# Latent heads of an attention block on eight cores: the row maxima from pairs of 64-row products, with two shared pairs of banks

## The chip, the cores and the metric

The kernel runs on all 8 cores of one Trainium2 chip. Each core takes one half of one of the four sequences and runs the same program; no core talks to another. The metric is the device time of the slowest core, in microseconds. Before the change it is 284.31 us, the median of 3 runs (284.03 to 284.9).

## The reference, cut to what matters

The block is a latent attention over 1024 tokens (8 heads), followed by two layers of windowed attention with a feed-forward part. The change touches the latent attention alone:

```python
c_q = h_t @ W_DQ + b_DQ;  c_kv = h_t @ W_DKV + b_DKV
q = concat(c_q @ W_UQ + b_UQ, c_q @ W_QR + b_QR)      # per head 128 + 32
k = concat(c_kv @ W_UK + b_UK, h_t @ W_KR + b_KR)     # per head 128 + 32 (the last 32 shared)
scores = einsum('bhsd,bhtd->bhst', q, k) / sqrt(160)
attn = softmax(scores, axis=-1)                       # over 1024 keys
o = einsum('bhst,bhtd->bhsd', attn, v)
out = o.reshape(b, s, H * 128) @ W_O + b_O            # then gated and added to x
```

The key weights are absorbed into the query, so that a score is a product over 64 numbers (32 latent, 32 rotary) that all heads share on the side of the keys.

## The kernel before, in words

A core has 580 query rows (5 tiles of 116, `T` and `NT`) and 1024 keys (8 tiles of 128, `KT`). Queries and keys are kept in 16 bits as a high part and a rest. `k1` holds the 64 rows of the high part of the keys and under them the 64 rows of the rest; `q1` holds the high part of the query twice, so one product over 128 rows gives high query times the whole key. `k2` and `q2` add the rest of the query and, in one more row, the negative of the row maximum.

Per head (`u`) the stages are these. `query`: the query of the head into a bank (L615), copied out by ScalarE (ACT) as `q1` (L741) and by VectorE (DVE) as `q2` (L793). `max`: ten products of 116 queries by 512 keys (L625), each into one of three banks `m0` to `m2`; `reduce`: DVE takes the maximum of each (L799, half a row of keys), and `join` takes the smaller of the two negated halves (L803). `rows`: five small products turn the maxima into a row (L636), which ACT places in `q2` (`place`, L764, L765). `score`: ten chunks, eight of one key tile by 464 queries and two of four key tiles by the other 116, each by two products into `s0` or `s1` (L654, L655); `exp` by ACT (L758). `weigh`: per key tile four products side by side, each into 32 output columns of the array (L665); GpSimd (POOL) adds the weights of tiles to `sums` (L952), and `sum` multiplies these by ones, again four side by side (L678). `invert` and `divide` on DVE (L808, L816) end the head; after four heads `output` (L696) and `add`.

The order is written out by hand. `HEAD_AT`, `STACK_AT` and `OTHER_AT` give each stage of each head a number; `head_order` sorts by it, and each engine goes through its own stages in that one order. The numbers set the order alone; what an engine waits for is said by semaphores. A bank of the class `Bank` counts its uses: `wait_free` waits until all readers of the use before are done. Before the change `bank_q` is such a bank, shared by `query`, `rows` and `output`, and the three `m` banks are counted by `max_free`.

Ahead of the heads `latent_keys` makes keys and queries, behind them `local_layers` runs the two windowed layers (scores there by L1237: 64 rows by 64 columns of the array, four such products side by side).

Of the kernel before, what the change touches and what calls it, by code (L numbers as in the profile page):

```python
# [91 lines left out]
class Bank:  # L92
# [3 lines left out]
    def __init__(self, ctx, nc, g, name):  # L96
        self.data = ctx.enter_context(nc.psum_tensor(name, [P, BANK], F32))
# [3 lines left out]
    def use(self, key, readers):  # L101
        self.turns[key] = (self.uses + 1, self.released, self.released + readers)
        self.uses, self.released = self.uses + 1, self.released + readers
# [5 lines left out]
    def wait_full(self, eng, key):  # L109

        eng.wait_ge(self.full, self.turns[key][0])
# [12 lines left out]
def latent_keys(nc, g):  # L124


    with ExitStack() as ctx:
# [146 lines left out]
        def _(act):  # L274
# [124 lines left out]
    query=((0.00, 2.60),  # L399
        (6.87, 16.31),  # L400
        (18.07, 25.07),
        (28.59, 33.60),
        (38.99, 44.00),
        (49.39, 54.40),
        (59.79, 64.80),
        (71.29, 76.30)),
    query_hi=((0.41, 3.09),
        (7.28, 16.77),
        (18.74, 25.52),
        (29.00, 33.88),  # L410
        (39.40, 44.28),
        (49.80, 54.68),
        (60.20, 65.08),
        (71.70, 76.58)),
    query_lo=((1.00, 3.69),
        (8.84, 17.29),
        (19.62, 26.02),
        (29.59, 34.28),
        (39.99, 44.68),
        (50.39, 55.08),  # L420
        (60.79, 65.48),
        (72.29, 76.98)),
    max=((1.08, 1.73, 2.39, 3.54, 4.64, 6.66, 7.95, 8.38, 8.90, 10.85),
# [7 lines left out]
    reduce=((1.60, 2.32, 3.04, 5.08, 7.13, 8.19, 9.44, 10.37, 11.22, 11.93),  # L431
# [7 lines left out]
    join=((12.65,),  # L439
        (20.94,),  # L440
        (28.42,),
        (39.55,),
        (49.95,),
        (60.35,),
        (71.52,),
        (82.25,)),
    rows=((13.05,),
        (21.36,),
        (30.36,),
# [1262 lines left out]
```

## Time and profile before

| | |
|---|---|
| median of 3 runs | 284.31 us (284.03 to 284.9) |
| profiled execution | 284.05 us |
| its span, slowest core (core 3) | 282.3 us (all cores: 279.1 to 282.3) |
| TensorE (PE) busy | 246.0 us, 87% |
| VectorE (DVE) busy | 194.6 us, 69% |
| ScalarE (ACT), GpSimd (POOL) busy | 170.9 us, 61% each |

The span runs from the first to the last instruction of the core; the profiled execution took 284.05 us, 1.75 us more than its span. The page comes from one execution. A busy PE is one that has a matmul in flight: matmuls overlap, and each is given with its whole latency, so that the distance between the starts of two of them tells what one costs, and the chain of waits counts them by that distance.

In the trace `keys` ends at about 22 us, the heads run from 21 to 126 us and the windowed layers from there to the end.

### The profile page before, as it was taken

What the parts mean: (1) busy time and instruction counts of PE and PEld (TensorE: products, weight loads), DVE (VectorE), ACT (ScalarE), POOL (GpSimd) and SP (SyncE); (2) the same over time, 40 slices, a digit from 0 to 9 for tenths busy, and PEclk for the clock granted to TensorE, in tenths of its full rate; (3) what the DMA queues carried; (4) which work ended last, traced back from release to release, by engine and by line L of the source; (5) the groups of instructions that cost most, each with busy time, mean ns of one, the idle gap of its engine ahead of it and who ended that gap; (6) DMA issues with size and microseconds to landing.
All of it is one profiled execution on the core that took longest, in us unless ns stands there. A gap on an engine that the chain in (4) does not pass through costs nothing.

```text
span 282.3 us, 6774 instructions; the slowest of 8 cores (279.1 to 282.3 us)
## 1 busy us (share of the span) xinstructions
PE 246.0 (87%) x2475; PEld 161.6 (57%) x2475; DVE 194.6 (69%) x463; ACT 170.9 (61%) x456; POOL 170.9 (61%) x178
## 2 busy tenths in 40 slices
PE   8779699999999999986985887897989898977993
PEld 8547254554555654473663455764766664756882
DVE  3639869789889793368867866577568777855322
ACT  2464167567566567504556586868768779856640
POOL 8000749698998988505466797758158678564200
PEclk9889879999999999999899999999999999997999
DMA  6896000000000000000110011100101100300001
GB/s 160 192 331 230 0 2 1 2 2 1 2 2 0 3 3 2 0 2 0 39 37 0 3 38 39 38 2 0 39 1 41 35 4 0 77 8 0 3 0 37
DMA packets 4256, 9.76 MB, mean 35 GB/s; under 512 B 880, under 2 KB 1808, under 8 KB 3968
## 3 DMA queue, kind: packets, MB, share of 16 engines
q1 hardware_dynamic: 4224, 9.33, 12.6%
q8 instruction: 20, 0.33, 0.4%
q14 instruction: 12, 0.10, 0.1%
HBM read 6.41 MB, written 0.29 MB: 24 GB/s over the span
## 4 chain that ended last, share of the span: by engine, by line
PE 63%; DVE 13%; ACT 13%; issue 7%; DMA 1%; POOL 0%; ACTq 0%; DVEq 0%
PE bank_o L665 7%; PE bank_a L1207 7%; PE bank_s L654 7%; PE bank_m L625 6%; PE bank_s L655 6%; ACT local_probs L1368 3%; PE bank_ol L1260 3%; PE bank_f L1296 3%; PE bank_sc L1237 3%; PE bank_f L1306 2%; DVE max_part L799 2%; PE bank_a L1269 2%; PE bank_o L678 2%; PE bank_p L1246 2%; PE bank_t L1222 2%
## 5 line engine op out<-in xcount | busy, mean ns | idle before, releaser
L758 ACT ACTIVATE probs<-bank_s 128x464 f32<-128x464 f32 x80 | 42.9, 557 | 17.8 <-PE bank_s L655 13.8
L799 DVE TENSOR_REDUCE max_part<-bank_m 116x1 f32<-116x512 f32 x80 | 51.0, 675 | 2.2 <-PE bank_m L625 1.8
L952 POOL TENSOR_TENSOR sums<-sums,probs 128x580 f32<-128x580 f32 x28 | 39.6, 1414 | 4.3 <-ACT probs L758 0.5
L1540 POOL TENSOR_TENSOR local_rot_sin<-local_qk,rope_l 128x256 f32<-128x256 f32 x40 | 29.4, 759 | 20.0 <-ACT local_qk L1337 20.0
L1207 PE MATMUL bank_a<-ffn,rows_hT 128*128 128x512 f32 x60 | 31.9, 625 | 6.2 <-DVE local_rot L1425 4.1
L1368 ACT ACTIVATE local_probs<-bank_sc,local_neg_max 128x128 f32<-128x128 f32 x80 | 28.2, 369 | 14.5 <-DVE local_neg_max L1461 14.5
L1555 POOL TENSOR_TENSOR local_probs<-local_probs,local_rsum 128x512 f32<-128x512 f32 x20 | 21.4, 1070 | 21.4 <-DVE local_rsum L1466 21.4
L625 PE MATMUL bank_m<-k,q 128*116 128x512 f16 x80 | 32.2, 409 | 2.3 <-DVE max_part L799 1.9
L654 PE MATMUL bank_s<-q,k 128*128 128x116 f16 (+1 forms) x128 | 32.6, 297 | 0.3 <-ACT probs L758 0.3
L655 PE MATMUL bank_s<-q,k 128*128 128x116 f16 (+1 forms) x128 | 32.2, 293 | 0.0
L952 POOL TENSOR_TENSOR sums<-probs 128x580 f32<-128x580 f32 x16 | 22.6, 1414 | 9.7 <-ACT probs L758 8.5
L1546 POOL TENSOR_TENSOR local_rot<-local_rot,local_rot_sin 128x512 f32<-128x512 f32 x20 | 25.3, 1270 | 0.7 <-DVE local_rot L1425 0.3
L665 PE MATMUL bank_o<-probs,val 128*32 128x145 f32 x512 | 24.1, 295 | 0.0
L654 PEld LDWEIGHTS bank_s<-q,k 128*128 128x128 f16 x128 | 12.8, 102 | 13.1 <-issue 6.7
L665 PEld LDWEIGHTS bank_o<-probs,val 128*32 128x32 f32 x512 | 12.2, 109 | 11.8 <-issue 6.0
L1551 POOL TENSOR_TENSOR local_rot<-local_rot,local_rinv 128x512 f32<-128x512 f32 x10 | 11.3, 1130 | 11.7 <-DVE local_rinv L1444 11.3
L625 PEld LDWEIGHTS bank_m<-k,q 128*116 128x116 f16 x80 | 10.9, 138 | 11.5 <-issue 4.6
L1461 DVE TENSOR_REDUCE local_neg_max<-bank_sc 128x4 f32<-128x512 f32 x20 | 13.4, 685 | 5.9 <-PE bank_sc L1237 5.8
L1471 DVE COPY local_pT<-bank_p 128x512 f32<-128x512 f32 x20 | 13.6, 681 | 4.9 <-PE bank_p L1246 4.9
L1368 ACT ACTIVATION_READ_ACCUMULATOR local_probs<-bank_sc,local_neg_max 128x1 f32 x80 | 16.7, 209 | 0.0
L1222 PE MATMUL bank_t<-early,local_rot 128*128 128x128 f32 x80 | 12.8, 284 | 4.1 <-DVE local_rot L1449 3.3
L1425 DVE TENSOR_TENSOR local_rot<-bank_a,rope_l 128x512 f32<-128x512 f32 x20 | 13.8, 688 | 3.0 <-ACT local_sq L1338 2.8
(207 smaller groups left out, 548.4 us busy)
## 6 DMA issues: line engine op xcount, KB each, us to landing
ffn<-in_ffn SPq DMA_DIRECT2D x2, 1668.0 KB, 17.3
v_mix<-v_now SPq DMA_DIRECT2D x20, 128.0 KB, 2.3
mla_vo<-in_mla_vo SPq DMA_DIRECT2D x1, 644.0 KB, 7.6
rope<-in_rope SPq DMA_DIRECT2D x1, 640.0 KB, 19.9
early<-in_early SPq DMA_DIRECT2D x1, 322.0 KB, 5.1
x<-in_x_own SPq DMA_DIRECT2D x1, 320.0 KB, 3.5
mla_qk<-in_mla_qk SPq DMA_DIRECT2D x1, 260.0 KB, 6.4
wmod<-in_wmod SPq DMA_DIRECT2D x1, 256.0 KB, 6.3
```

The source lines that it names most:

```text
L625: pe.matmul(bank_m[(u * MAXIMA + i) % NMB][0:T, :], q1[:, u % NQB, t * T:(t + 1) * T], g.k1[:, j * BANK:(j + 1) * BANK], start=True, stop= ...
L654: pe.matmul(out, g.k1[:, t * P:(t + 1) * P], q1[:, u % NQB, cols], start=True, stop=False)
L655: mm = pe.matmul(out, g.k2[:, t * P:(t + 1) * P], q2[:, u % NQB, cols], start=False, stop=True)
L665: mm = pe.matmul(bank_o[u % NOB][DC * j:DC * (j + 1), o_part], g.val[:, t, :], probs[:, t, j * QQ:(j + 1) * QQ], start=(t == 0), stop=(t = ...
L758: act.activation(out, of, ACT.Exp).then_inc(exp_done, 1)
L799: dve.tensor_reduce(max_part[0:T, u % 2, t, j:j + 1], bank_m[(u * MAXIMA + i) % NMB][0:T, :], AX.X, ALU.max, negate=True).then_inc(max_fre ...
L952: pool.tensor_tensor(sums[:, u % 2, n, :], before, probs[:, t, :], ALU.add).then_inc(sum_step, 1)
L1207: pe.matmul(bank.data[:, :], hT[:, t.l, t.own], wqkv(t.l)[:, columns * INNER:(columns + 1) * INNER], start=True, stop=True).then_inc(bank. ...
L1368: ex = act.activation(probs[:, t.two, h, p, :], bank.data[:, p * P:(p + 1) * P], ACT.Exp, bias=neg_max[:, t.two, h, p:p + 1], accum_out=su ...
L1540: pool.tensor_tensor(rot_sin[:, t.two, i, :, to], qk[:, t.two, i, :, of], g.rope_l[:, t.l, t.t:t.t + 1, 2 + i, to].to_broadcast([P, LH, ha ...
L1546: pool.tensor_tensor(flat(rot[:, t.two, i]), flat(rot[:, t.two, i]), flat(rot_sin[:, t.two, i]), ALU.add).then_inc(added_done[i], 1)
L1555: pool.tensor_tensor(probs[:, t.two, h], probs[:, t.two, h], rsum[:, t.two, h, :, None].to_broadcast([P, PAIRS, P]), ALU.mult).then_inc(p_ ...
```

## The change

The maximum pass is done otherwise. For each query tile of 116 there are two products over 64 rows: the high query by the high part of the first 512 keys (rows 0 to 63 of the array), and by that of the other 512 keys (rows 64 to 127), which a new tile `k3` holds in its lower 64 rows. They go to two neighbouring banks, and one maximum over 1024 columns takes both; `join` is gone. The maximum is thereby of the product with the high part of the key alone (the row that is subtracted need not be the exact maximum: the same row is in numerator and denominator).

The four banks `bank_q`, `m0`, `m1`, `m2` become two pairs of neighbouring banks, `pair0` and `pair1`. `query` (now both parts in one use), `max`, `rows` and `output` take them in turn, in the order in which the stages stand. The sums of heads 1 to 3 come in three parts instead of two: tile 7 is multiplied by ones directly, and POOL adds one tile less. The products for the bias stand in one stage, in `s0` behind those for the values. The table of the order is new throughout; the banks of the windowed layers are allocated in another order, to lie on the new ones.

The core of the diff (of the table of the order, two lines of each side):

```diff
 def keys():            # ACT
-    for j in range(2):
-        act.wait_ge(k_mm, j + 1)
-        act.activation(g.k1[:, j * BANK:(j + 1) * BANK], bank_k[j][:, :], ACT.Identity, bias=ec("bkv")).then_inc(k_hi, 1)
+    act.wait_ge(k_mm, 1)
+    act.activation(g.k1[:, 0:BANK], bank_k[0][:, :], ACT.Identity, bias=ec("bkv")).then_inc(k_hi, 1)
+    act.wait_ge(k_mm, 2)
+    act.activation(g.k3[LAT:P, :], bank_k[1][LAT:P, :], ACT.Identity, bias=ec("bkv")[LAT:P, :]).then_inc(g.k3_done, 1)
+    act.activation(g.k1[:, BANK:S], bank_k[1][:, :], ACT.Identity, bias=ec("bkv")).then_inc(k_hi, 1)
...
-    max=((1.08, 1.73, 2.39, 3.54, 4.64, 6.66, 7.95, 8.38, 8.90, 10.85),
-        (12.63, 13.33, 13.76, 14.18, 14.88, 15.49, 16.10, 16.77, 17.38, 18.27),
+    max=((-13.27, -3.31, -3.30, -3.29, 2.68), (9.15, 9.65, 10.80, 11.96, 14.02), (18.72, 19.12, 20.73, 21.05, 23.35), (25.06, 28.03, 28.77, 29.77, 32.60), (37.55, 38.69, 38.92, 41.53, 41.83), (46.81, 46.82, 49.09, 49.66, 52.23), (57.36, 57.80, 61.82, 62.13, 64.66), (69.29, 69.59, 70.65, 71.76, 72.81)),
...
-SUMS = [(range(0, REST), range(REST, KT))] * (H - 1) + [(range(0, 2), range(2, 4), *(range(t, t + 1) for t in range(4, KT)))]
-MAXIMA = 2 * NT
-NSB, NMB, NOB = 2, 3, 2
+SUMS = [(range(0, REST), range(REST, KT))] + [(range(0, REST), range(REST, KT - 1), range(KT - 1, KT))] * 3 + [(range(0, REST), range(REST, KT))] * 3 + [(range(0, 2), range(2, 4), *(range(t, t + 1) for t in range(4, KT)))]
+NSB, NOB = 2, 2
...
-        bank_q = Bank(ctx, nc, g, "bank_q")
-        m0, s1, s0, m2, o0, m1, o1 = (ctx.enter_context(nc.psum_tensor(f"bank_{n}", [P, BANK], F32)) for n in ("m0", "s1", "s0", "m2", "o0", "m1", "o1"))
-        bank_m, bank_s, bank_o = (m0, m1, m2), (s0, s1), (o0, o1)
+        bank = lambda n: ctx.enter_context(nc.psum_tensor(f"bank_{n}", [P, BANK], F32))
+        s1 = bank("s1")
+        pair0 = Bank(ctx, nc, g, "pair0", S)
+        s0, o0, o1 = bank("s0"), bank("o0"), bank("o1")
+        pair1 = Bank(ctx, nc, g, "pair1", S)
+        pairs, pair_of = (pair0, pair1), {}
+        bank_s, bank_o = (s0, s1), (o0, o1)
...
         for name, which in stages_in_order:
-            if name in ("query", "output", "rows") and not (name == "output" and which[0] == LAST and which[1] > 0):
-                bank_q.use((name, *which), 1)
+            if name in ("query", "max", "rows", "output") and not (name == "output" and which[0] == LAST and which[1] > 0):
+                key = (name, *which)
+                pair_of[key] = pairs[len(pair_of) % 2]
+                pair_of[key].use(key, *((2, 2) if name == "query" else (1,)))
...
-            def max_scores(u, i):
-                t, j = i // 2, i % 2
+            def max_scores(u, t):
+                pair = pair_of["max", u, t]
                 pe.wait_ge(q_hi, QUERY_TURN[u, t // 4])
-                if u == 0 and i < 2:
-                    pe.wait_ge(g.k_lo, i + 1)
-                if u == 0 and i == 2:
-                    pe.wait_ge(g.k2_done, 1)
-                wait(pe, max_free, u * MAXIMA + i - NMB + 1)
-                pe.matmul(bank_m[(u * MAXIMA + i) % NMB][0:T, :], q1[:, u % NQB, t * T:(t + 1) * T], g.k1[:, j * BANK:(j + 1) * BANK],
-                          start=True, stop=True).then_inc(max_mm, 1)
+                if u == 0 and t == 0:
+                    pe.wait_ge(g.k3_done, 1)
+                    pe.wait_ge(g.cq_lo, 2)
+                pair.wait_free(pe, ("max", u, t))
+                of = q1[:, u % NQB, t * T:(t + 1) * T]
+                pe.matmul(pair.data[0:T, 0:BANK], of[0:LAT, :], g.k1[0:LAT, 0:BANK], start=True, stop=True)
+                pe.matmul(pair.data[0:T, BANK:S], of[LAT:P, :], g.k3[LAT:P, :], start=True, stop=True).then_inc(pair.full, 1)
...
-            def maximum(u, i):
-                t, j = i // 2, i % 2
-                dve.wait_ge(max_mm, u * MAXIMA + i + 1)
-                dve.tensor_reduce(max_part[0:T, u % 2, t, j:j + 1], bank_m[(u * MAXIMA + i) % NMB][0:T, :], AX.X, ALU.max, negate=True).then_inc(max_free, 1)
-
-            def join_maxima(u):
-                dve.wait_ge(max_free, (u + 1) * MAXIMA)
-                dve.tensor_reduce(neg_max[0:T, u % 2, :], max_part[0:T, u % 2, :, :], AX.X, ALU.min).then_inc(max_done, 1)
+            def maximum(u, t):
+                pair = pair_of["max", u, t]
+                pair.wait_full(dve, ("max", u, t))
+                dve.tensor_reduce(neg_max[0:T, u % 2, t:t + 1], pair.data[0:T, :], AX.X, ALU.max, negate=True).then_inc(pair.free, 1)
...
         def _(pe):             # scores: what the first chunk of head 0 waits for
+                    pe.wait_ge(bias_done, 1)
                     pe.wait_ge(g.filled, g.fills)
                     pe.wait_ge(wov_ev, 1)
                     pe.wait_ge(mod_ev, 1)
-                    pe.wait_ge(gate_step, 1)
```

What this does to the order shows in three places. On PE in the middle of the heads before the change (chunks of head 4 between maxima of head 5; the names behind the line are output bank and operands, and x4 stands for the four products side by side), each maximum is one product among the scores:

```order
L625 MATMUL bank_m1<-k1,q1 116x512
L665 MATMUL bank_o1<-probs,val 32x145 x4
L654 MATMUL bank_s0<-q1,k1 128x464
L655 MATMUL bank_s0<-q2,k2 128x464
L625 MATMUL bank_m2<-k1,q1 116x512
L654 MATMUL bank_s1<-q1,k1 128x464
L655 MATMUL bank_s1<-q2,k2 128x464
L625 MATMUL bank_m0<-k1,q1 116x512
```

On PE at about the same place after it (chunks of head 4, maxima of head 5):

```order
L593 MATMUL bank_o1<-probs,val 32x145 x8
L606 MATMUL bank_o1<-sums,ones 32x145 x4
L582 MATMUL bank_s0<-q1,k1 128x464
L583 MATMUL bank_s0<-q2,k2 128x464
L582 MATMUL bank_s1<-q1,k1 128x464
L583 MATMUL bank_s1<-q2,k2 128x464
L550 MATMUL pair0<-k1,q1 116x512
L551 MATMUL pair0<-k3,q1 116x512
L550 MATMUL pair1<-k1,q1 116x512
L551 MATMUL pair1<-k3,q1 116x512
```

Scores, maxima and weighings stand in longer runs of their kind; a maximum is two rows that fill one pair, and two pairs may follow each other.

On PE at the end of head 7 before the change (the last scores of the latent attention):

```order
L654 MATMUL bank_s0<-q1,k1 128x464
L655 MATMUL bank_s0<-q2,k2 128x464
L665 MATMUL bank_o1<-probs,val 32x145 x4
L654 MATMUL bank_s1<-q1,k1 128x464
L655 MATMUL bank_s1<-q2,k2 128x464
L665 MATMUL bank_o1<-probs,val 32x145 x20
L678 MATMUL bank_o1<-sums,ones 32x145 x8
L678 MATMUL bank_o1<-probs,ones 32x145 x16
```

The same end after it:

```order
L593 MATMUL bank_o1<-probs,val 32x145 x4
L582 MATMUL bank_s0<-q1,k1 128x464
L583 MATMUL bank_s0<-q2,k2 128x464
L582 MATMUL bank_s1<-q1,k1 128x464
L583 MATMUL bank_s1<-q2,k2 128x464
L593 MATMUL bank_o1<-probs,val 32x145 x16
L606 MATMUL bank_o1<-sums,ones 32x145 x8
L606 MATMUL bank_o1<-probs,ones 32x145 x16
```

Scores go two by two there, and the weighings wait for their turn in larger blocks.

On DVE in head 0 before the change (`m0` to `m2` are halves of maxima, `val` and `out_bias` additions that are done once, the `q2` row the query of head 1), other work stands between the last maxima:

```order
L799 TENSOR_REDUCE max_part<-bank_m1 116x1
L872 TENSOR_TENSOR val<-bank_o0,early 128x256
L799 TENSOR_REDUCE max_part<-bank_m2 116x1
L793 SCALAR_TENSOR_TENSOR q2<-bank_q,bq,q1 64x464
L799 TENSOR_REDUCE max_part<-bank_m0 116x1
L877 TENSOR_TENSOR out_bias<-bank_o1,brow 128x128
```

After it, the last two maxima of head 0 (the first two rows) come ahead of that work:

```order
L731 TENSOR_REDUCE neg_max<-pair0 116x1
L731 TENSOR_REDUCE neg_max<-pair1 116x1
L725 SCALAR_TENSOR_TENSOR q2<-pair0,bq,q1 64x464
L725 SCALAR_TENSOR_TENSOR q2<-pair0,bq,q1 64x116
L807 TENSOR_TENSOR out_bias<-bank_s0,brow 128x128
L801 TENSOR_TENSOR val<-bank_o0,early 128x256
```

## Rows read from the trace of the kernel before

**Rows 1.** The page: span, and PE's busy time, share and instructions.

```profile
span 282.3 us, 6774 instructions; the slowest of 8 cores (279.1 to 282.3 us)
PE 246.0 (87%) x2475; PEld 161.6 (57%) x2475; DVE 194.6 (69%) x463; ACT 170.9 (61%) x456; POOL 170.9 (61%) x178
```

**Rows 2.** Windows: stretch, its length, busy us per engine, granted PE clock, DMA.

```profile
21.00:33.50 12.50, 9.22 (x72) 6.66 (x73) 12.12 (x30) 3.59 (x8) 4.72 (x10) 0.97 0.40 134
33.50:107.20 73.70, 73.70 (x847) 39.70 (x849) 62.07 (x117) 46.12 (x93) 61.03 (x49) 0.96 0.01 2
104.90:121.30 16.40, 16.12 (x279) 8.47 (x278) 5.83 (x13) 8.93 (x17) 10.67 (x8) 1.00 0.01 2
61.39:72.05 10.66, 10.66 (x133) 5.58 (x137) 9.31 (x19) 7.00 (x14) 9.62 (x7) 1.00 0.01 2
72.05:82.70 10.65, 10.65 (x133) 5.56 (x137) 9.40 (x20) 7.00 (x14) 9.93 (x9) 1.00 0.01 3
34.00:39.40 5.40, 5.40 (x22) 2.81 (x22) 3.28 (x6) 2.63 (x6) 0.08 (x1) 0.50 0.00 0
```

**Rows 3.** Chain of waits in the heads: start us, share of the chain in us, what.

```profile
54.80 0.20 PE bank_s L654
54.99 0.20 PE bank_s L655
55.19 0.22 PE bank_m L625
55.40 0.39 PE bank_o L665 x8
55.79 0.30 PE bank_s L654
56.09 0.20 PE bank_s L655
...
61.39 0.88 PE bank_o L665 x24
```

**Rows 4.** Chain of waits in the windowed layers, products in halves of the array.

```profile
160.98 1.11 PE bank_ol L1260 x32
...
188.96 0.43 PE bank_sc L1231 x2
189.39 1.03 PE bank_sc L1237 x32
190.42 0.59 PE bank_p L1246 x4
...
261.84 0.44 PE bank_p L1246 x4
```

**Rows 5.** Groups of instructions: line, engine, names, shapes, count, busy us, mean ns.

```profile
L799 DVE TENSOR_REDUCE max_part<-bank_m 116x1 f32<-116x512 f32 x80 | 51.0, 675 | 2.2 <-PE bank_m L625 1.8
...
L793 DVE SCALAR_TENSOR_TENSOR q<-bank_q,bq,q 64x464 f16<-64x464 f32 x8 | 5.5, 692 | 6.2 <-ACT q L741 6.1
...
L793 DVE SCALAR_TENSOR_TENSOR q<-bank_q,bq,q 64x116 f16<-64x116 f32 x8 | 2.6, 330 | 1.8 <-ACT q L741 1.5
...
L803 DVE TENSOR_REDUCE neg_max<-max_part 116x5 f16<-116x10 f32 x8 | 1.3, 166 | 0.3
...
L328 ACT ACTIVATE k<-bank_k,early 64x512 f16<-64x512 f32 x2 | 1.2, 674 | 0.0
```

**Rows 6.** Timeline of DVE in head 0: start us, duration, line, shapes, idle before.

```profile
23.37 1.88 DVE L799 TENSOR_REDUCE max_part<-bank_m 116x1 f32<-116x512 f32 x3
...
28.89 0.41 DVE L872 TENSOR_TENSOR val<-bank_o,early 128x256 f32<-128x256 f32 x1
...
29.82 0.68 DVE L793 SCALAR_TENSOR_TENSOR q<-bank_q,bq,q 64x464 f16<-64x464 f32 x1
```

**Rows 7.** Timeline of PE: first row of maxima, last maximum, last sum.

```profile
33.47 0.54 PE L636 MATMUL bank_q<-ident_h,neg_max 116*1 116x116 f16 x5 [0.91 <-DVE neg_max L803]
...
104.69 0.38 PE L625 MATMUL bank_m<-k,q 128*116 128x512 f16 x1
...
120.17 1.17 PE L678 MATMUL bank_o<-probs,ones 128*32 128x145 f32 x32
```

More of the change, by code:

```diff
@@ L92, with __init__, use, wait_full @@
 class Bank:
-    def __init__(self, ctx, nc, g, name):
-        self.data = ctx.enter_context(nc.psum_tensor(name, [P, BANK], F32))
+    def __init__(self, ctx, nc, g, name, width=BANK):
+        self.data = ctx.enter_context(nc.psum_tensor(name, [P, width], F32))
         self.full, self.free = g.sem(f"{name}_full"), g.sem(f"{name}_free")
         self.uses, self.released, self.turns = 0, 0, {}
-    def use(self, key, readers):
+    def use(self, key, readers, parts=1):
         self.turns[key] = (self.uses + 1, self.released, self.released + readers)
-        self.uses, self.released = self.uses + 1, self.released + readers
+        self.uses, self.released = self.uses + parts, self.released + readers
     def wait_free(self, pe, key):
         wait(pe, self.free, self.turns[key][1])
-    def wait_full(self, eng, key):
-        eng.wait_ge(self.full, self.turns[key][0])
+    def wait_full(self, eng, key, part=0):
+        eng.wait_ge(self.full, self.turns[key][0] + part)
     def wait_read(self, eng, key, but=0):
@@ new lines @@
+    invert=((23.77,), (33.21,), (42.44,), (52.14,), (67.44,), (79.22,), (86.46,), (108.18,)),
+    divide=((29.53,), (37.42,), (48.68,), (54.83,), (68.49,), (82.27,), (93.27,), (109.69,)))
+STACK_AT = dict(
+    output=((57.49, 59.89), (95.38, 98.09, 102.60)),
+    add=((62.16, 63.06), (100.89, 101.69, 119.49)))
+OTHER_AT = dict(
+    absorb1=-23.07,
+    bias_add=7.07,
+    rows0=-3.32,
+    values=5.28,
+    values_out=7.38,
+    absorb0=-18.47,
+    absorb_out=2.89,
+    rows1=-8.12,
+    rows_out=1.85,
+    gate0=-28.22,
+    gate1=-25.12,
+    bias=-14.90)
@@ L528, in head_order @@
             for i, at in enumerate(times):
-                if name in ("join", "rows", "place", "invert", "divide"):
+                if name in ("query", "rows", "place", "invert", "divide"):
                     put(at, name, u)
@@ L610, in _, with queries @@
         def _(pe):
[L611 removed]
+            def queries(u):
+                pair = pair_of["query", u]
                 if u == 0:
                     pe.wait_ge(g.wq_lo, 4)
[L614 to L626 removed]
+                pair.wait_free(pe, ("query", u))
+                for j in range(2):
+                    pe.matmul(pair.data[:, j * BANK:j * BANK + width(j)], g.wq[:, u, :], g.cq[:, QSPLIT[j]], start=True, stop=True).then_inc(pair.full, 1)
@@ L628, in max_rows @@
             def max_rows(u):
-                pe.wait_ge(max_done, u + 1)
+                pair = pair_of["rows", u]
+                last = {pair_of["max", u, t]: t for t in range(NT)}
+                for of, t in last.items():
+                    of.wait_read(pe, ("max", u, t))
                 if u == 0:
                     pe.wait_ge(ident_set, 1)
-                bank_q.wait_free(pe, ("rows", u))
+                pair.wait_free(pe, ("rows", u))
                 for t in range(NT):
                     row = LAT + 32 * (t // 4)
-                    mm = pe.matmul(bank_q.data[row:row + 1, (t % 4) * T:(t % 4 + 1) * T], neg_max[0:T, u % 2, t:t + 1], ident_h[0:T, 0:T],
+                    mm = pe.matmul(pair.data[row:row + 1, (t % 4) * T:(t % 4 + 1) * T], neg_max[0:T, u % 2, t:t + 1], ident_h[0:T, 0:T],
@@ L696, in output @@
                         mm = pe.matmul(bank[rows, n * D:(n + 1) * D], o_stack[:, stack, queries_of], g.wov[:, stack, :], start=True, stop=True)
-                mm.then_inc(last_mm if last else bank_q.full, 1)
+                mm.then_inc(last_mm if last else pair_of["output", stack, i].full, 1)
             def modulation_rows(parts):
@@ L739, in query_hi @@
             def query_hi(u, j):
-                bank_q.wait_full(act, ("query", u, j))
-                act.activation(q1[:, u % NQB, QSPLIT[j]], bank_q.data[:, 0:width(j)], ACT.Identity, bias=g.bq[:, u:u + 1]).then_inc(q_hi, 1)
+                pair = pair_of["query", u]
+                pair.wait_full(act, ("query", u), j)
+                act.activation(q1[:, u % NQB, QSPLIT[j]], pair.data[:, j * BANK:j * BANK + width(j)], ACT.Identity, bias=g.bq[:, u:u + 1]).then_inc(q_hi, 1)
             def exps(u, c):
@@ L837, in rows_of @@
                 if i == 0:
-                    bank_q.wait_read(dve, ("output", LAST, 0))
+                    pair_of["output", LAST, 0].wait_read(dve, ("output", LAST, 0))
                 else:
```

153 lines of the change are left out of this document (44 added, 109 removed), and 34 rows, old and new, of tables (exp, max, reduce, score).

## The prediction

> **What bounds the kernel now.** I read the page's head first. PE is busy for 87% of the span, DVE for 69%, ACT and POOL for 61% each [rows 1]. These are averages over three stages, so the windows come next. In the heads, from the first row of maxima at 33.5 us to 107.2, PE is busy for all of 73.70 us, DVE for 62.07, POOL for 61.03, ACT for 46.12 [rows 2]. A busy PE can be one that merely has latency in flight, so the chain of waits decides: there one PE instruction stands behind another with nothing between (0.20, 0.20, 0.22, 0.39, 0.30, ...) [rows 3]. One head lasts 10.66 us; its PE is full, DVE has 9.31 us, POOL 9.62, ACT 7.00, and the next head reads the same [rows 2]. PE sets the pace, and POOL and DVE lie about 1 us below it. Before 33.5 us it is otherwise: from 21 us on DVE is busy for 12.12 of 12.50 us while PE is for 9.22 [rows 2], so DVE, with the maxima of head 0, sets when the row product at 33.47 can start [rows 7]. Behind the last maximum (104.69) PE works on alone to the last sum, which ends at 121.34 [rows 7]; 16.12 of 16.40 us are busy [rows 2].
>
> So the sum has three pieces: DVE up to the first rows, PE from there to the last maximum, PE from there to the last sum. The windowed layers follow.
>
> **Prices on PE.** A product of 512 columns costs 0.22 us, one of 464 costs 0.20 [rows 3]; I take 0.215 for a maximum. Two groups of weighing (x8) cost 0.39, six (x24) cost 0.88, so one group is (0.88 - 0.39)/4 = 0.1225 for four products of one key tile's half, 0.245 for a key tile (x8), and 0.39 - 0.245 = 0.145 is the entrance. The score behind it takes 0.30 where the others take 0.20 [rows 3], so the return is 0.10. An excursion of the array into narrow columns and back costs 0.245, a change of shape 0.1225. That is the price which the new order pays more often and the new maxima pay for the first time.
>
> How two products in the two halves of the rows run is not in the heads before. The nearest rows are in the windowed layers. There 32 products of 64 rows by 64 columns take 1.03 us, 0.032 each; the four full ones behind them take 0.44/4 = 0.11 each where nothing has to be left. That is 3.4 side by side. Products in halves of the columns alone take 1.11/32 = 0.035, where half of 0.11 would be 0.055: 1.6 side by side [rows 4]. The rows' halves thus bring the other 3.4/1.6 = 2.1: they run beside each other, and a pair costs what one product costs, 0.215. Leaving such a shape costs 0.59 - 0.44 = 0.15 [rows 4]; so a change lies between 0.10 and 0.15, and I keep 0.1225, the mean of the narrow excursion.
>
> **Up to the first rows.** ACT makes one more copy of 512 keys ahead of the first query: +0.67 [rows 5]. On DVE ten maxima of 0.64 (1.88/3, back to back [rows 6]) and the join of 0.17 [rows 5] give way to five of 1024 columns. That width isn't in the trace. From below: the slope of DVE in another operation, (0.692 - 0.330)/(464 - 116) = 1.04 ns a column [rows 5], gives 0.64 + 512 x 1.04 = 1.17; from above, two maxima as they are, 2 x 0.675 = 1.35 [rows 5]. I take 1.17, as nothing in the row says that a second fixed part is paid. 5 x 1.17 = 5.85 against 6.57: -0.72 (at 1.35: +0.18). The query of head 1 (0.68) and the values (0.41) on DVE [rows 6] go behind the last maximum of head 0: -1.09. Together 0.67 - 0.72 - 1.09 = -1.1.
>
> **From the rows to the last maximum.** The orders give the counts. Single maxima there: 69 before, 35 pairs after: (35 - 69) x 0.215 = -7.3. More weighing and summing is drawn in ahead of the last maximum: 6 key tiles, and 4 sum parts (one is the tail's, three are the new parts of heads 1 to 3): 10 x 0.245 = +2.45. Changes of shape: 74 before, 99 after, +25 x 0.1225 = +3.06. Together -1.8. DVE's head becomes 9.31 - 10 x 0.64 - 0.17 + 5 x 1.17 = 8.59 us (9.5 at the upper bound); both stay under a PE head of about 10.4. POOL's load falls in heads 1 to 3, so PE stays the bound.
>
> The new wait is for the pairs. A maximum in a pair holds it until DVE has read 1024 columns, and the query, the rows and the output take their turn in the same two pairs, where there were three banks and one apart. Behind a maximum that waits on PE stand the scores and weighings of the head before, so ACT and POOL would wait with it. Lower bound: nothing, since between two uses of a pair the order mostly has two to four scores of 0.20 + 0.20 [rows 3] or a weighing, as long as the 1.17 that DVE needs. Upper bound: where two pairs follow each other, the third use waits for a whole maximum, about 1 us a head. I went through heads 3 to 5 with these durations and found nearly no wait; I take 0.1 a head, +0.7 over seven.
>
> **Behind the last maximum.** The same scores lie there as before, but 7 key tiles and sum parts less are left: -7 x 0.245 = -1.72; changes of shape fall from 23 to 16: -7 x 0.1225 = -0.86. Together -2.6 of 16.4 us. That is safe only while the exponentials keep up: ACT has 8.93 of 16.40 us there [rows 2], which leaves room.
>
> **The windowed layers.** Nothing changes but which banks they lie on: 0, with +-1 for which engine reads beside which.
>
> **The sum.** -1.1 - 1.8 + 0.7 - 2.6 = -4.8. The profiled execution took 284.05 us, 1.75 beside its span of 282.3; that gives 279.25. The median of the runs is 0.26 above it: 279.5 us. The clock is a matter of its own: from 34.0 to 39.4 us PE ran at a granted clock of 0.50 [rows 2], the lower of the two levels, 1.2 GHz, right behind the stretch in which PE had 9.22 of 12.50 us to do. At full clock its 5.4 us would be 2.7. The change moves what PE does ahead of it, so it can fall away or double: +-2.6. The likeliest case has 277.5 to 281.7, from the two ends of the pair waits and of the maxima's width with a part of this.
>
> **Rivals.** *First: the halves don't run side by side* in 16 bits with 116 columns out and 512 in. What counts for it: the trace shows it for small 32-bit products in quarters of the array alone. Against: the 3.4 [rows 4] can't come about without it. Price: a second 0.215 for each of 40 pairs, +8.6, about 288. It decides from 4.8/40 = 0.12 us per pair, somewhat more than half a product. This is the slower case. Chance 0.10.
>
> *Second: going into halves of the rows and out costs nearly nothing*, since the columns stay as they are and only the narrow shape empties the array. For it: no row shows that shape by itself; 0.15 [rows 4] mixes rows and columns. Against: in the products that I can see, every change costs its 0.10 to 0.15. Price: some 51 changes by halves of rows go from the sum, -6 on PE. Then DVE and POOL, a microsecond below, take over a part, -4.5 in all: 275. Chance 0.13. The Trainium skill (TensorEngine Tiling (Array Packing), section Tiling Modes) says that a change of the tiling mode drains TensorE, without a price; by that this rival falls, and the row of 0.15 agrees with it, while no run here shows it for halves of rows alone. The same page (section Theoretical Speedup) gives up to two times for a contraction of 64 or less; by that a pair costs what one product did, which is what the rows of the windowed layers say as well.
>
> *Third: the pairs chain PE to DVE.* With two pairs for everything, a pair of maxima, the rows and the next query can each stand behind one DVE read. For it: DVE has 9.31 of 10.66 us [rows 2], and its queue goes through its own stages in order, so a maximum often stands behind something else. Against: the walk above. Price: one wait of 0.7, about half a maximum, per head costs 7 x 0.7 = +5 in place of 0.7: 279.5 + 4.3 = 283.8, no change within a microsecond, and slower by a further us if the sum parts, too, wait for POOL. Chance 0.17.
>
> **How the numbers follow.** Forecast 0.60, no concurrency 0.10, cheap change 0.13, chained pairs 0.17. About 0.3%, 0.85 us, is what a measurement of this kernel can tell from no change. Faster: nearly all of 0.60 and 0.13 = 0.70, and 0.03 of the chained case: 0.73. Same: 0.01 + 0.07 = 0.08. Slower: 0.10 and what is left of the chained case and the clock, 0.19. The range must reach the cheap case's middle, 275, and over the chained one to near the one without concurrency, 286.5.
>
> **What would show it.** The first row product should start at about 32.4 us in place of 33.47. The new maximum should take 1.2 to 1.35 us. The start of a second product of a pair should lie a few ns behind that of the first; if it lies 0.2 behind, the first rival holds. From a score to a pair and on to the next score should be 0.215 + 0.245; if it is 0.25 to 0.3, the second. Idle time of PE ahead of the pairs, ended by DVE, of more than 0.3 us a head would be the third. Last maximum to last sum should be 13.8 us. I would be most wrong if ACT or POOL turned out to be late in the longer runs of one kind, which I only walked through.

## The result and the profile after

The changed kernel takes 280.8 us (median of 4 runs, 280.5 to 282.63), the one before 284.19 in the same runs: 0.9889, 95% interval 0.9844 to 0.9935. It is 3.4 us faster, where 4.8 was forecast. The times given leave out executions in which single cores or a die were slower at a lower clock: three, two and three of four in the runs late tail, gates late, and gates and warm (285.6 to 287.6 us), and one or two in each of five other runs.

The page of the changed kernel, its head (to be read beside [rows 1]):

```profile
span 280.8 us, 6740 instructions; the slowest of 8 cores (275.6 to 280.8 us)
PE 247.5 (88%) x2499; PEld 162.1 (58%) x2499; DVE 192.1 (68%) x415; ACT 170.4 (61%) x457; POOL 166.8 (59%) x175
```

The shares hardly move. The slowest core of this execution says little, as the view of the cores shows (span, mean granted clock):

```profile
core 0: 277.2 us, clock 0.962
...
core 3: 275.6 us, clock 0.962
core 4: 280.8 us, clock 0.932
core 5: 277.4 us, clock 0.962
```

Core 4 lost 4 us ahead of the heads at the lower clock and made this execution the longest of the four (282.63 us). So I compare the two programs by stages and by the median over their eight cores, from the starts of PE's products in each core's timeline (core 0 of the changed kernel here):

```profile
31.20 0.54 PE L564 MATMUL pair<-ident_h,neg_max 116*1 116x116 f16 x5 [0.52 <-DVE neg_max L731]
...
101.00 0.42 PE L551 MATMUL pair<-k,q 64*116 64x512 f16 x1
...
113.45 1.17 PE L606 MATMUL bank_o<-probs,ones 128*32 128x145 f32 x32
```

These are the first row product, the last maximum and the last sum, which for core 3 of the kernel before stand in [rows 7]. The last of the 32 sums starts at 114.33. The medians:

| us, median of 8 cores | before | after | difference | forecast |
|---|---|---|---|---|
| start to first row product | 32.85 | 31.39 | -1.46 | -1.1 |
| from there to the last maximum | 71.07 | 69.80 | -1.27 | -1.1 |
| from there to the last sum | 16.37 | 13.34 | -3.03 | -2.6 |
| from there to the end (windowed layers) | 160.41 | 162.52 | +2.11 | 0 |
| span | 280.61 | 277.31 | -3.30 | -4.8 |

At the last sum the change is 5.8 us ahead (120.24 to 114.46), 1.0 more than forecast. Then 2.1 us are given back in layers that it doesn't touch.

Why, is seen in windows of four microseconds, counted from the last sum; shown are the third to the fifth (in the two ahead of them the two kernels agree as well). Columns are as in [rows 2], the granted clock is the third number from the end. First core 0 before:

```profile
128.04:132.04 4.00, 1.25 (x5) 0.46 (x4) 3.72 (x11) 2.58 (x7) 2.70 (x4) 1.00 0.00 0
132.04:136.04 4.00, 4.00 (x22) 2.61 (x22) 3.62 (x17) 2.25 (x6) 1.44 (x2) 1.00 0.30 65
136.04:140.04 4.00, 4.00 (x17) 2.81 (x17) 3.41 (x8) 1.44 (x4) 2.85 (x3) 0.65 0.02 5
```

The same windows after, core 0:

```profile
122.33:126.33 4.00, 1.25 (x5) 0.46 (x4) 3.72 (x11) 2.58 (x7) 2.70 (x4) 1.00 0.00 0
126.33:130.33 4.00, 4.00 (x12) 2.21 (x11) 3.56 (x16) 1.16 (x4) 1.44 (x2) 0.57 0.21 46
130.33:134.33 4.00, 4.00 (x25) 3.19 (x25) 2.64 (x8) 2.47 (x6) 1.81 (x2) 0.89 0.11 24
```

In the first row, every engine has the same work to a hundredth of a microsecond. Behind it the clock before stays at 1.00 and falls one row later; after the change it falls at once, to the lower of the two levels (0.50, 1.2 GHz), and PE does 12 instructions in place of 22. The clock records of the cores say the rest: at 0.50 core 0 ran from 137.2 to 140.6 and from 150.9 to 154.3 us before, and from 126.6 to 130.0, 133.4 to 136.8 and 252.9 to 256.3 after. (What lies in the last two microseconds of each core isn't counted.)

That the other order of the banks isn't the cause follows from cores of both kernels, and of the experiments on them, whose clock fell at the same places of these layers:

| stretches at 0.50 in the windowed layers | on banks as before | on banks as after |
|---|---|---|
| one, near 254 us | 160.16 (before, core 6) | 160.09 (full rows, core 1) |
| near 133 to 138 and again near 255 | 161.22 (before, core 1) | 161.34 (gates late, core 1) |
| near 133 to 137 and near 147 to 151 | 160.35 (before, core 0) | 160.45 (gates and warm, core 4) |
| none | 158.71 (before with filling, core 5) | 158.73 (full rows, core 0) |

With the same clock the same layers take the same time within 0.12 us. From 158.7 up, the length is a matter of the clock. (The filling, one of the experiments, adds ten records in a gap.)

### The profile page after: what moved, and what is told of

Same layout as the page of the kernel before. It is cut to its first block, busy times and chain, and to the rows that moved or that the text cites. A ratio compares the mean times of both kernels' runs of the same rounds, so it can differ in the third digit from the quotient of the medians.

```text
span 280.8 us, 6740 instructions; the slowest of 8 cores (275.6 to 280.8 us)
## 1 busy us (share of the span) xinstructions
PE 247.5 (88%) x2499; PEld 162.1 (58%) x2499; DVE 192.1 (68%) x415; ACT 170.4 (61%) x457; POOL 166.8 (59%) x175
## 4 chain that ended last, share of the span: by engine, by line
PE 67%; DVE 12%; ACT 12%; issue 6%; DMA 1%; POOL 0%; DVEq 0%; ACTq 0%
PE bank_s L582 8%; PE bank_a L1138 7%; PE bank_o L593 7%; PE bank_s L583 6%; PE pair L550 4%; PE bank_ol L1191 3%; ACT local_probs L1299 3%; PE bank_f L1227 3%; PE bank_sc L1168 3%; PE bank_o L606 2%; PE bank_f L1237 2%; PE bank_p L1177 2%; PE bank_t L1153 2%; PE bank_a L1200 2%; DVE local_rot L1356 1%
## 5 line engine op out<-in xcount | busy, mean ns | idle before, releaser
L731 DVE TENSOR_REDUCE neg_max<-pair 116x1 f16<-116x1024 f32 x40 | 47.4, 1218 | 8.7 <-PE pair L551 8.6
L883 POOL TENSOR_TENSOR sums<-sums,probs 128x580 f32<-128x580 f32 x25 | 35.4, 1415 | 4.4 <-ACT probs L687 1.3
L1138 PE MATMUL bank_a<-ffn,rows_hT 128*128 128x512 f32 x60 | 33.1, 646 | 5.4 <-DVE local_rot L1356 4.1
L582 PE MATMUL bank_s<-q,k 128*128 128x116 f16 (+1 forms) x128 | 32.3, 299 | 0.1
L583 PE MATMUL bank_s<-q,k 128*128 128x116 f16 (+1 forms) x128 | 31.8, 294 | 0.0
L593 PE MATMUL bank_o<-probs,val 128*32 128x145 f32 x512 | 22.7, 293 | 0.0
L582 PEld LDWEIGHTS bank_s<-q,k 128*128 128x128 f16 x128 | 12.3, 99 | 16.9 <-issue 8.5
L1482 POOL TENSOR_TENSOR local_rot<-local_rot,local_rinv 128x512 f32<-128x512 f32 x10 | 11.3, 1131 | 12.6 <-DVE local_rinv L1375 12.3
L550 PE MATMUL pair<-k,q 64*116 64x512 f16 x40 | 16.0, 425 | 2.9 <-DVE neg_max L731 1.7
L593 PEld LDWEIGHTS bank_o<-probs,val 128*32 128x32 f32 x512 | 13.9, 109 | 8.0 <-issue 6.6
L846 POOL TENSOR_SCALAR gain<-ffn 128x64 f32<-128x64 f32 x4 | 1.5, 369 | 25.9 <-DVE mod L821 25.7
L551 PE MATMUL pair<-k,q 64*116 64x512 f16 x40 | 16.2, 428 | 0.0
```

The costliest lines, as they stand in the source:

```text
L550: pe.matmul(pair.data[0:T, 0:BANK], of[0:LAT, :], g.k1[0:LAT, 0:BANK], start=True, stop=True)
L582: pe.matmul(out, g.k1[:, t * P:(t + 1) * P], q1[:, u % NQB, cols], start=True, stop=False)
L583: mm = pe.matmul(out, g.k2[:, t * P:(t + 1) * P], q2[:, u % NQB, cols], start=False, stop=True)
L593: mm = pe.matmul(bank_o[u % NOB][DC * j:DC * (j + 1), o_part], g.val[:, t, :], probs[:, t, j * QQ:(j + 1) * QQ], start=(t == 0), stop=(t = ...
L731: dve.tensor_reduce(neg_max[0:T, u % 2, t:t + 1], pair.data[0:T, :], AX.X, ALU.max, negate=True).then_inc(pair.free, 1)
L883: pool.tensor_tensor(sums[:, u % 2, n, :], before, probs[:, t, :], ALU.add).then_inc(sum_step, 1)
```

## The experiments

**What a pair of row halves costs.** The chain of waits of the changed kernel, core 3, where [rows 3] stood:

```profile
87.09 0.20 PE bank_s L582
87.28 0.20 PE bank_s L583
87.48 0.35 PE pair L550
87.83 0.30 PE bank_s L582
88.14 0.20 PE bank_s L583
88.33 0.35 PE pair L550
88.69 0.63 PE bank_o L606 x16
```

Both products of a pair start within 4 ns of each other, so the second takes no time in the chain. The pair has 0.35 and the score behind it 0.30 in place of 0.20: 0.45 us for an excursion, where the forecast had 0.215 + 0.245 = 0.46. (The timeline puts 0.09 of it ahead of the pair, as a later start, and 0.14 behind the pair's own 0.215.) Two full products of 0.215 would cost 0.43. So the first experiment puts these back in heads 1 to 7:

```diff
+                if u > 0:
+                    for j in range(2):
+                        mm = pe.matmul(pair.data[0:T, j * BANK:(j + 1) * BANK], of, g.k1[:, j * BANK:(j + 1) * BANK], start=True, stop=True)
+                    mm.then_inc(pair.full, 1)
+                    return
```

> The changed kernel, but in heads 1 to 7 each pair of banks is filled by two products over all 128 rows (high query by the whole key, as before the change); head 0 keeps the row halves, and the order, the pairs of banks and the 1024-wide maximum stay. Theory: a lone pair of row halves costs 0.357 + 0.09 us with its change of shape, two full products 2 x 0.215 = 0.43, so the 18 or so lone ones would be 0.016 cheaper each, while the 6 sets of two pairs in a row lose 0.18 each and some 5 pairs beside narrow products 0.1 each: from the first rows to the last maximum +1.3 us (69.8 to about 71), the time +1 to +1.5, about 282. Rival, that running side by side halves the price of a maximum: 35 x 0.215 = +7.5, about 288.

The middle stage took 71.99 us against 69.80: +2.2, more than the +1.3 of the theory and far from the +7.5 of the rival. The time was 283.19 us (0.9961 of before, 0.9936 to 0.9987), but it is no evidence on the pairs: in the profiled execution (281.48) the windowed layers took 160.1 in place of 162.5, and the median core ended at 277.15, as in the changed kernel (277.31). In its timeline two pairs of full products behind each other take 57.30 - 56.43 = 0.87 us, 0.435 a pair:

```profile
56.43 1.03 PE L552 MATMUL pair<-k,q 128*116 128x512 f16 x4
57.30 0.36 PE L587 MATMUL bank_s<-q,k 128*128 128x464 f16 x1
...
59.05 0.64 PE L552 MATMUL pair<-k,q 128*116 128x512 f16 x2
59.53 0.36 PE L587 MATMUL bank_s<-q,k 128*128 128x464 f16 x1
```

In the chain of the changed kernel, two pairs of halves behind each other between scores:

```profile
67.11 0.35 PE pair L550
67.47 0.00 PE pair L551
67.47 0.21 PE pair L550
67.68 0.00 PE pair L551
67.68 0.30 PE bank_s L582
```

That is 0.35 + 0.21, and 0.10 that the score behind takes more, 0.66 us in place of 0.87. The one pair of full products behind a narrow sum (at 59.05) takes 0.48 to the next score; a pair of halves at the same place takes 0.35 (56.69 to 57.04 on core 0).

Over all 35 pairs, running side by side is worth 2.2/35 = 0.06 us a pair here, since a lone pair pays for the change of shape what it saves on the stream. It also tells what in the change pays. From the first row product to the last sum the median core takes 87.44 us before, 85.18 with full rows and 83.14 after the change: 2.0 of these 4.3 us are the halves', and 2.3 come with what the run with full rows keeps, the new order, the shared pairs and the wide maximum (head 0 keeps its halves in that run). The other half of the question is what a pair costs when the two can't run together:

```diff
-                act.activation(g.k3[LAT:P, :], bank_k[1][LAT:P, :], ACT.Identity, bias=ec("bkv")[LAT:P, :]).then_inc(g.k3_done, 1)
+                act.activation(g.k3[0:LAT, :], bank_k[1][0:LAT, :], ACT.Identity, bias=ec("bkv")[0:LAT, :]).then_inc(g.k3_done, 1)
...
-                pe.matmul(pair.data[0:T, BANK:S], of[LAT:P, :], g.k3[LAT:P, :], start=True, stop=True).then_inc(pair.full, 1)
+                pe.matmul(pair.data[0:T, BANK:S], of[0:LAT, :], g.k3[0:LAT, :], start=True, stop=True).then_inc(pair.full, 1)
```

> The changed kernel with both products of a pair in the upper half of the rows (the new key tile holds its rows there), so that they can't run side by side; all else is the same. Theory: the pair costs a second 0.215 us, 35 times between the first rows and the last maximum: +7.5 (69.8 to 77.3), and the start, where VectorE sets the end, hardly changes; about 288. Rival, that starts 3 ns apart in the trace hide that one of the two waits inside: no change.

The second product now starts 0.26 us behind the first, and the next score 0.31 behind that:

```profile
55.61 0.42 PE L550 MATMUL pair<-k,q 64*116 64x512 f16 x1
55.87 0.38 PE L551 MATMUL pair<-k,q 64*116 64x512 f16 x1
56.18 0.37 PE L582 MATMUL bank_s<-q,k 128*128 128x464 f16 x1
```

The middle stage took 77.4 us on cores whose clock fell as in the changed kernel: +7.6 for an expected +7.5. The time, 293.47, is 5.5 above what I wrote: on half of the cores the low clock in the heads lasted 3.4 us longer (78.8), and the windowed layers took 162 to 168.6. With the two products one behind the other the change would have been slower by 3%; that was the first rival, and it is out.

**The third sum part.**

```diff
-SUMS = [(range(0, REST), range(REST, KT))] + [(range(0, REST), range(REST, KT - 1), range(KT - 1, KT))] * 3 + [(range(0, REST), range(REST, KT))] * 3 + [(range(0, 2), range(2, 4), *(range(t, t + 1) for t in range(4, KT)))]
+SUMS = [(range(0, REST), range(REST, KT))] + [(range(0, REST), range(REST, KT - 1), range(KT - 1, KT))] * 0 + [(range(0, REST), range(REST, KT))] * 3 + [(range(0, REST), range(REST, KT))] * 3 + [(range(0, 2), range(2, 4), *(range(t, t + 1) for t in range(4, KT)))]
```

(The stages of the parts that fall away go from the table of the order too.)

> The changed kernel with the sums of heads 1 to 3 in two parts again, POOL adding one more tile in each. Theory: PE saves three groups and some of their changes of shape, 3 x 0.245 to 3 x 0.49 = 0.7 to 1.5 us, and POOL's 3 x 1.42 us more lie in its slack: -0.7 us, about 280. Rival: the third part is there because POOL is late in these heads; then PE waits for the sums, up to 1.4 us per head, +1 to +4 us.

From the first rows to the last sum it took 84.4 us in place of 83.1: not 0.7 less but 1.3 more, so this theory missed. The waits of PE in the heads of core 0 (what waits, for whom, us in total, times, longest) are in the changed kernel

```profile
PE pair L550 <- DVE q L725: 0.6, 1, 0.6
PE pair L564 <- DVE neg_max L731: 0.5, 1, 0.5
```

and with two parts

```profile
PE bank_o L606 <- POOL sums L883: 1.7, 4, 0.6
PE pair L550 <- DVE q L725: 0.6, 1, 0.6
PE pair L564 <- DVE neg_max L731: 0.6, 1, 0.6
```

So the rival holds: POOL had no slack for 3 x 1.42 us, and the extra products on PE buy more than they cost. The whole time (287.76) is worse by far more, but that is the clock again, in the layers behind:

```profile
core 3: 277.8 us, clock 0.962
core 4: 284.8 us, clock 0.934
core 5: 279.5 us, clock 0.950
core 6: 285.7 us, clock 0.927
```

On cores 1, 4, 6 and 7 it stayed at 0.50 for 17 us from 128 us on, and the windowed layers took 167.4 to 168.7 there, 160.8 to 162.1 on the others. In each of the five executions at least one core had a mean clock of 0.934 or less and ended at 284 us or later.

**The clock in the windowed layers.** Three experiments on the changed kernel put unneeded products at the start of these layers, or move them (two long lines are cut short):

```diff
+            def load_warm(i):
+                load(i)
+                if i < 3:
+                    keep_warm(pe, g, bank_p.data, (6, 6, 2)[i])
...
-            run(dict(load=warm_after(load, 2), ...
+            run(dict(load=load_warm, ...
```

> The changed kernel with unneeded products (6, 6 and 2 of 128 x 128, twice that many records) behind the first three loads at the start of the windowed layers, where PE otherwise waits for VectorE. Theory: the windowed layers are 2.1 us longer after the change (162.5 against 160.4 from the last sum to the end) only because the granted clock falls to 0.50 at 126 us, behind a stretch in which PE had little to do; with the gaps filled it does not fall there, and the part is 1 us or more shorter: about 279.5. Rival: the other order of the banks makes these layers slower; then nothing changes, or it is slower by what the products cost (up to 1 us).

The fall at 126 us is gone on all eight cores, as the theory said. But it came later instead (at 133 to 137 us on four cores, at 144 to 152 on three), and the products ahead of the first projections delay these by 0.8 us (7.39 us behind the last sum in place of 6.60): 162.5 us, no gain; time 280.76. Core 7, which kept its clock till the end, took 159.86.

```diff
-                        keep_warm(pe, g, bank_s[0], 9)
+                        keep_warm(pe, g, bank_s[0], 15)
```

> The changed kernel with 6 more unneeded products (12 records, 1.5 us) between the last sum and the output of the last heads, so that the windowed layers, otherwise the same, come 1.2 to 1.5 us later. Theory: what the clock grants them depends on when they lie, not on their work; the stretches at 0.50 shift or vanish and from the last sum to the end it is anything from 161.9 (as before the change, plus 1.5) to 164. Rival, that these layers are slower by banks: 162.5 + 1.5 = 164.0, with the falls of the clock at the same places behind the last sum.

Part of the six products went into a gap that is idle otherwise, so these layers come 0.94 us later, not 1.5, the same on every core (first load 6.67 us behind the last sum in place of 5.73). From the last sum to the end the median core took 162.19 us, that is 161.25 for what took 162.5: the same work, with six more products ahead of it, was faster there. The falls lie at 133 us on five cores and at 128 on two; on core 3 the clock fell at 126.6 and stayed low for 17 us, and there these layers took 169.45. The time is 281.39, of a single execution, so a delay by itself is no remedy. The third fills only the idle 1.7 us behind the second load (the diff is against the first of these; 2 products behind the first load stand in the changed kernel already):

```diff
-                    keep_warm(pe, g, bank_p.data, (6, 6, 2)[i])
+                    keep_warm(pe, g, bank_p.data, (2, 5, 0)[i])
```

> The changed kernel with 5 unneeded products (10 records, 1.25 us) in the idle 1.7 us of PE behind the second load of the windowed layers alone. Theory: the earlier filling took away the fall of the clock at 126 us, but half of its products stood before needed work and cost 1.3 us; this one costs nothing, and without the fall at 126 the windowed layers take 161.5 or less (162.5 in the changed kernel): -1 us, about 279.8. Rival: the fall only moves to the next thin stretch, behind 133 or 144 us; then 162 to 162.5 and no change.

277.7 us, 0.9768 of before (0.9740 to 0.9795): ten records that compute nothing take 3.1 us off the changed kernel, more than expected. Core 0, the windows that stood above:

```profile
122.80:126.80 4.00, 2.37 (x15) 1.63 (x14) 3.72 (x11) 2.58 (x7) 2.70 (x4) 1.00 0.00 0
126.80:130.80 4.00, 4.00 (x22) 2.62 (x22) 3.62 (x17) 2.26 (x6) 1.44 (x2) 1.00 0.29 65
```

PE is busy for 2.37 us instead of 1.25, and the next window runs at 1.00. Six cores then have a single stretch at 0.50 (near 144 us; 159.2 to 159.5 us), two have theirs near 133 and 252 (161.4). None falls at 126 us. The kernel before got the same filling, last of all:

> The kernel before the change with the same 5 unneeded products behind the second load of the windowed layers. Theory: the windowed layers are the same work in both kernels, and only the clock they are granted differs; with the gap filled they take what they take in the changed kernel with the gap filled, 159.4 us (160.4 in the kernel before): about 283.2. The changed kernel with the filling (277.7) then stands 5.5 us below it, which is what the change is worth in the heads. Rival: the banks, or the time at which these layers lie, give the two kernels different layers even so; then 160.4 or more, and 284.2 or above.

284.17 us, no change (1.0000, 0.9985 to 1.0015). In the profiled execution the median core took 159.4, as expected, but the slowest core had its two falls at 138 and 258 us as ever (161.29). The time is that of the slowest core, so the theory of one length for both kernels misses: what the filling gives depends on where the falls lie without it, and in the kernel before no core falls behind that gap. With the filling in both, the change is worth 6.5 us (284.17 to 277.7).

**The start.** Two edits, apart and together: the nine gate operations behind the maxima, and products in PE's idle time in head 0.

```diff
-    gate0=-28.22,
-    gate1=-25.12,
+    gate0=7.40,
+    gate1=7.41,
```

> The changed kernel with nine small gate operations on VectorE (2.3 us, between the third and the fourth maximum of head 0) put behind the values of head 0. Theory: VectorE ends the maxima of head 0 2.3 us earlier, but then TensorE's own work ahead of the row product (the values, 3.1 us at the lower clock, and the next query, 0.67) is late: the first rows 0.5 us earlier, not 2.3; the time -0.5 to 0. Rival: VectorE alone bounds the start; then -2.3 us.

```diff
+                if u == 0 and 0 < t < 4:
+                    keep_warm(pe, g, bank_s[1] if False else bank_o[1], 3)
```

> The changed kernel with 3 unneeded products (6 records) behind each of the second to fourth pair of maxima in head 0, where TensorE otherwise stands idle 0.7 to 0.9 us for VectorE. Theory: the granted clock falls to 0.50 at about 28 us because TensorE idles there, and stays low until 38 us; with the idle time filled it stays at 1.00, the 7 us of the heads at the lower clock are done in about 3.5, and the first rows come no later: -3 us, about 278. Rival: the fall has come already for what lies before 22 us; then the fillers run at half speed and cost up to 2 us.

> Both edits at once: the late gate operations and the fillers in head 0. Theory: with the clock kept up, TensorE's values and query take 1.9 us in place of 3.8, so VectorE is what is late, and its 2.3 us then count: -3 and a further -1.5 to -2.3, about 276. Rival: the two take from the same time, no more than the better of the two.

Gates late: from the first maximum to the row product 8.55 us (8.91 in the changed kernel), 0.4 less, about as expected: of 2.3 us taken from DVE only this much shows, so DVE alone bounds the start by no more than that. But then 71.79 to the last maximum in place of 69.80; time 281.12. Fillers: the low clock in the heads lasts 6.8 us on all cores, in place of 10.2 on most, but doesn't go away; the time is 280.7, so this theory missed. Both: 7.61 to the row product, 1.3 earlier, and three cores keep their full clock through the heads. Yet every core takes 71.84 from there to the last maximum, with and without that clock, and the time is 280.53, of a single execution; this theory missed as well. The waits of PE on core 2, which kept its clock:

```profile
PE pair L550 <- DVE q L727: 1.5, 1, 1.5
PE pair L550 <- DVE neg_max L733: 1.3, 1, 1.3
PE bank_o L608 <- POOL sums L885: 1.2, 1, 1.2
PE bank_s L584 <- ACT probs L689: 0.9, 1, 0.9
```

POOL begins its work in the heads with tables that wait for the gates. In the changed kernel (core 3):

```profile
28.75 1.71 POOL L846 TENSOR_SCALAR gain<-ffn 128x64 f32<-128x64 f32 x4 [21.65 <-DVE mod L821]
...
36.73 1.41 POOL L883 TENSOR_TENSOR sums<-probs 128x580 f32<-128x580 f32 x1 [2.60 <-ACT probs L687]
```

and with the gates late (core 2):

```profile
34.83 1.71 POOL L848 TENSOR_SCALAR gain<-ffn 128x64 f32<-128x64 f32 x4 [27.73 <-DVE mod L823]
...
40.19 1.42 POOL L885 TENSOR_TENSOR sums<-probs 128x580 f32<-128x580 f32 x1
```

The first sum starts 3.5 us later, 2.9 if counted from each core's first maximum (22.16 and 22.70), and the gain is paid back there. The tables don't need the gates, so the next run has both edits and takes the wait away by taking the tables first:

```diff
-            pool.wait_ge(gated, 1)
             gains()
```

> The late gates and the fillers in head 0 together, and POOL no longer waits for the gates before it scales its tables (5.4 us of work ahead of its first sum). Theory: with both edits alone, what the row products and the clock gave (1.3 us at 40 us on cores that kept their clock) was lost by 50 us, because POOL began its sums 2.5 us later and PE waited 1.2 us for them; with POOL's tables done early, PE waits no more for POOL and from the first maximum to the last takes 79.4 - 2 = 77.4 us or less (78.7 in the changed kernel): about 279. Rival: VectorE, which now has its gates ahead of the maxima of head 1 (1.5 us of wait there), is what takes the gain back; then it stays at 79.4.

From the first maximum to the last: 77.3 us on the three cores with the full clock, 78.3 to 78.4 on the others (78.7 in the changed kernel), and the wait for POOL is gone. On core 5, PE waits are left for DVE alone:

```profile
PE pair L550 <- DVE neg_max L733: 1.5, 1, 1.5
PE pair L550 <- DVE q L727: 1.5, 1, 1.5
```

The time, 280.61, is the same as that of the changed kernel, as the windowed layers took 162.8 on seven cores and 165.9 on one. With the filling:

> The former two together. Theory: their gains add, 77.4 in place of 78.7 and 1 us in the windowed layers: about 278. Rival: what lies later depends on when it lies, so the windowed layers take anything from 160 to 163 and the sum of the two gains isn't seen.

277.53 us, 0.9773 of before (0.9736 to 0.9809). The median core is at 273.6 us, 1.5 below the filling alone (275.05), but the slowest core decides, and in time the two are equal. Both beat the two kernels given.

## Why the prediction was right, and where not

- **Start, -1.1; measured -1.46.** From the first maximum to the row product alone the median goes from 10.70 to 8.91 us, -1.79, where the two terms of DVE made -1.81. Within it the maxima gave less than forecast (5 x 1.218 in place of 6.57 is -0.48, not -0.72) and what moved behind them more; no run parts the two. ACT's copy, put at +0.67, shows as +0.27 in the median start of the first maximum (22.15 to 22.42), among cores that differ by more than 1 us. The new maximum takes 1.218 us, between the bounds of 1.17 and 1.35 and nearer to the lower, against 0.675 before [rows 5]:

```profile
L731 DVE TENSOR_REDUCE neg_max<-pair 116x1 f16<-116x1024 f32 x40 | 47.4, 1218 | 8.7 <-PE pair L551 8.6
```

- **Middle, -1.8 + 0.7; measured -1.27.** The price of an excursion was right (0.45 for 0.46). The wait for the pairs is right in sum and wrong in place, which is luck: it was put at 0.1 a head and comes once, 0.6 us, where the first maximum of head 1 needs the pair out of which DVE still reads that head's query (the line `pair L550 <- DVE q L725` above). Without it the stage gains 1.9, for the -1.8 of the sum. The sum has the new sum parts of heads 1 to 3 as a cost alone, and names POOL's load only as an aside; the run with two parts shows what they buy, as without them PE waits for POOL (+1.3).
- **Tail, -2.6; measured -3.03.** The rest is probably the one wait for an exponential, 0.3 us on core 0 before and gone after; that was not tested.
- **Windowed layers, 0 with +-1; measured +2.1.** This is the term that was mis-sized. The step asked which banks lie beside which and answered rightly that it costs nothing. It left out what the prediction itself said of the heads: that what PE is granted can change where nothing else does. I gave the clock +-2.6 us in the heads, where the longer stretch cost about 0.65 (on cores 2 and 3, with 6.8 us at the lower clock, from the first maximum to the last takes 78.05 us, on the others, with 10.2, about 78.7), and nothing in the 160 us behind. That the sum is off by no more than 1.5 us is in part luck: the other three stages gained 1.0 us more than forecast and hid about half of this.
- **Rivals.** No running side by side: out by the 4 ns and by the +7.6. The cheap change of shape: out by 0.35 and 0.30. The Trainium skill (TensorEngine Tiling (Array Packing), section Tiling Modes) says that a change of the tiling mode drains TensorE; this case's trace agrees, in that going into halves of the rows and out cost 0.09 + 0.14 = 0.23 us. The Trainium skill (the same page, section Theoretical Speedup) gives up to two times for a dimension of 64 or less; in the run with full rows, a pair of halves gained 0.06 us of 0.43. Chained pairs: it happened once, 0.6 us in head 1, not in every head.

What stays open: which of the windowed layers' thin stretches the clock falls behind. On five of eight cores the fall at 126 us was gone when six more products put the same work 0.9 us later. Lateness alone doesn't do it: core 4 of the changed kernel had everything 4 us later than the others and fell at the same place (11.6 us behind its last sum, 11.2 to 12.3 on the others). So what decides, the time at which the work lies against earlier changes of the clock or the work ahead of it, is not shown. Open, too, is how the 2.3 us that come without the halves divide among the new order, the shared pairs and the wide maximum.

## What to carry to other kernels

Price a change of the array's shape from the profile before counting on smaller tiles: a lone pair of half-row products between full ones cost 0.45 us, two full ones 0.43, so only pairs in a row (0.66 for 0.87), or behind narrow products (0.35 for 0.48), gain. An engine with a microsecond of slack in a head, as POOL here, can still be what a stage waits for in another; take its work away or add to it in a run before calling it slack. And in a kernel with idle stretches on TensorE look at the granted clock behind the part you change: the change gained 5.8 us up to the last sum and lost 2.1 behind it, and ten unneeded records in a known gap gave 3.1 back, while the same records did nothing for the kernel before.

## What the runs showed of the hardware

The granted clock can stay at 0.50 for very different lengths behind the same work: in the run with two parts it fell at about 128 us on seven cores and stayed low for 17 us on four of them, for 3.4 on the other three; on core 4, PE was busy for 16.40 of those 17.10 us. And its cost can vanish: in the run with gates and fillers, core 3, whose clock fell in the heads, was 1.25 us behind core 2, whose clock did not, at 40 us, and level again at 50. There PE on core 2 waited longer for POOL (1.16 us, against 0.85 on core 3), and 0.85 more for exponentials that had waited for POOL themselves.
